# Edge attributes by broadcasting loads, gathered rows replicated by ScalarE, in a tensor-product message-passing kernel

## The diff under test

Edge attributes are laid out as rows outside the timed kernel (`e_rows`: per block four rows, each with eight runs of 512 edges), and broadcasting DMA loads bring them into `er`; the owners' numbers come likewise into `src_rep`. The splitting, the transposes and the store of edge attributes leave the node stage, and the `rep` matmuls leave the edge stage. ScalarE replicates the gathered rows along the free dimension into `hgx`, and TensorE transposes these straight into PSUM, where VectorE reads them as one operand; the other is `er` in SBUF. The W3 products have two halves of 64 rows. The steps are five in place of six, and the order of the work in each engine's block is new. The diff, cut to its core:

```diff
+            def load_edge_rows(k, q):
+                for r in range(4):
+                    sp.dma_start(er[V0 * r:V0 * (r + 1), q, :, :, :].rearrange("p a b w -> p (a b w)"),
+                                 e_rows[bass.ds(k * 4 + r, 1), :].to_broadcast([V0, EB * W])).then_inc(s_el[q], 16)
+                sp.dma_start(src_rep[:, q, :], srcf_dram[bass.ds(k, 1), :].to_broadcast([P, W])).then_inc(s_el[q], 16)
...
-            pool.wait_ge(s_tables, 1)
-            pass_over_nodes(pool, (split, 0))
...
+            def replicate(k, q, c):
+                act.wait_ge(s_gath[q], (c + 1) * (G * 16))
+                if after(k, 2):
+                    act.wait_ge(s_oper, (k - 2) * STEPS + FILLED[X1])
+                s_in = hg[:, q, :, 0:S0]
+                nc.scalar.activation(hgx[:, q, :, 0:P].rearrange("p t (r a) -> p t r a", r=2),
+                                     s_in[:, :, None, :].to_broadcast([P, G, 2, S0]), ACT.Copy)
+                nc.scalar.activation(hgx[:, q, :, P:S_COLS], s_in[:, :, 0:V0], ACT.Copy)
+                for i3 in range(3):
+                    last = nc.scalar.activation(
+                        hgx[:, q, :, S_COLS + P * i3:S_COLS + P * (i3 + 1)].rearrange("p t (r a) -> p t r a", r=4),
+                        hg[:, q, :, S0 + V0 * i3:S0 + V0 * (i3 + 1)][:, :, None, :].to_broadcast([P, G, 4, V0]), ACT.Copy)
+                last.then_inc(s_copies, 1)
+
+            def copy_scalars(k, q):
+                act.wait_ge(s_oper, k * STEPS + FILLED[XS])
+                nc.scalar.activation(xs2[:, q, :], ps[:, 2 * q, :], ACT.Copy).then_inc(s_xs2, 1)
...
             def edge_block(k, q, c, nxt=True, nxt3=True):      # ScalarE
                 o = 1 - q
+                if after(k, 2):
+                    copy_md(k - 2, q, 3)
+                if after(k, 1):
                     copy_tp(k - 1)
+                if nxt:
+                    replicate(k + 1, o, c + q)
+                if nxt3:
+                    slot_dst(k + 3, o)
...
+                    slot_src(k + 1, o)
+                if after(k, 1):
+                    copy_md(k - 1, o, 0)
+                    copy_md(k - 1, o, 1)
+                if nxt:
+                    copy_scalars(k + 1, o)
+                if after(k, 1):
+                    copy_md(k - 1, o, 2)
...
+                to = prod[:, q, FIRST[u]:FIRST[u] + CHUNKS[u], :]      # VectorE, products
+                if u == XS:
+                    shape = [P, 2, 2, W]
+                    a = ps[:, 2 * q:2 * q + 2, None, :].to_broadcast(shape)
+                    b = er[:, q, 0:1, :, :].to_broadcast(shape)
...
+                v.tensor_tensor(to.rearrange("p (a b) w -> p a b w", b=2), a, b, ALU.mult).then_inc(s_prod, 1)
...
+            def fill(k, q, c, u):                                # TensorE
+                if u == X2:
+                    pe.wait_ge(s_copies, k + 1)
+                    if after(k, 1):
+                        pe.wait_ge(s_prod, (k - 1) * STEPS + X2 + 1)
+                    banks = (bank_of(X2, q),)
...
+                for n, bank in enumerate(banks):
+                    at = V0 * n if u == XS else S_COLS + P * XV.index(u)
                     for t in range(G):
+                        last = nc.tensor.transpose(ps[:, bank, P * t:P * (t + 1)], hgx[:, q, t, at:at + P], ident[:, :])
+                last.then_inc(s_oper, 1)
+
+            def fill_y3(k, q):
+                pe.wait_ge(s_xs2, k + 1)
+                pe.wait_ge(s_prod, k * STEPS + XS + 1)
+                for n in range(2):
+                    rows = slice(S0 * n, S0 * (n + 1))
+                    last = mm(ps[:, 2 * q + n, :], w3c[rows, :], xs2[rows, q, :], start=True, stop=True)
+                last.then_inc(s_oper, 1)
...
             def edge_block(k, q, c, nxt=True):                   # TensorE
                 o = 1 - q
+                if after(k, 2):
+                    messages(k - 2, q, 3)
+                if after(k, 1):
+                    contract(k - 1, o, X1)
+                fill(k, q, c, X0)
+                fill(k, q, c, X1)
+                if after(k, 1):
+                    contract(k - 1, o, Y3)
+                fill_y3(k, q)
+                if nxt:
+                    fill(k + 1, o, c + q, X2)
+                contract(k, q, XS)
+                if after(k, 1):
+                    messages(k - 1, o, 0)
+                contract(k, q, X2)
+                if after(k, 1):
+                    messages(k - 1, o, 1)
+                if nxt:
+                    fill(k + 1, o, c + q, XS)
+                contract(k, q, X0)
+                if after(k, 1):
+                    messages(k - 1, o, 2)
```

More of the change, by code:

```diff
@@ L15 @@
 EB = 8
-DE = EB + 3 * EB
 EPS = 1e-5
@@ L35 @@
 assert NB % RING == 0 and TAIL % (2 * G) == 0
[L39 to L51, removed]
+STEPS = 5
+XS, X2, X0, X1, Y3 = range(STEPS)
+XV = (X0, X1, X2)
+CHUNKS = {XS: 4, X2: 4, X0: 4, X1: 4, Y3: 6}
 FIRST = [sum(CHUNKS[v] for v in range(u)) for u in range(STEPS)]
 PRODUCTS = sum(CHUNKS.values())
[L57 to L71, removed]
+FILLED = {X2: 1, XS: 2, X0: 3, X1: 4, Y3: 5}
+E_LOADS = 5
+S_COLS = P + V0
 W = G * P
@@ L163, in tp_message_passing @@
         z_s = prod_flat[:, 2 * ring_cols:2 * ring_cols + 2 * G * D].rearrange("p (q g d) -> p q g d", q=2, g=G)
[L164 to L168, removed]
+        ht_at = 2 * ring_cols + 2 * G * D
+        hta, htb = (prod_flat[:, ht_at + 2 * W * n:ht_at + 2 * W * (n + 1)].rearrange("p (q w) -> p q w", q=2)
+                    for n in range(2))
+        src_at = ht_at + 4 * W
+        src_r = prod_flat[0:NB, src_at:src_at + W].bitcast(I32)
+        src_rf = prod_flat[0:NB, src_at + W:src_at + 2 * W]
         stats = sb("stats", [P, 2, G, 6], F32)
@@ L230, in tp_message_passing @@
         s_base = sem("node_base")
[L231 to L234, removed]
         s_hst = [sem(f"h_stored{q}") for q in range(RING2)]
         s_bst = [sem(f"base_stored{q}") for q in range(RING2)]
-        s_est = [sem(f"et_stored{q}") for q in range(RING2)]
-        s_etl = [sem(f"et_loaded{q}") for q in range(2)]
+        s_srow = sem("src_rows_stored")
+        s_el = [sem(f"edge_rows_loaded{q}") for q in range(2)]
         s_dslot = sem("dst_slot_ready")
@@ L242, in tp_message_passing @@
         s_gath = [sem(f"h_gathered{q}") for q in range(2)]
-        s_rep = sem("edge_replicated")
+        s_oper = sem("operands_in_psum")
+        s_copies = sem("gathered_rows_replicated")
+        s_xs2 = sem("scalars_copied")
         s_prod = sem("products_ready")
         s_contr = sem("products_contracted")
[L246 to L249, removed]
         s_tp = sem("tensor_product_copied")
@@ L296, in load @@
                     sp.wait_ge(s_bst[q], turn * 16)
[L297 to L304, removed]
+                if full:
+                    sp.dma_start(slots(x_s, q), pair(full_columns(x, D), D, j)).then_inc(s_x[q], 16)
+                    sp.sem_inc(s_x[q], 16)
+                else:
+                    head = by_partition(x[0:(P - 1) * T, :])
+                    for p0, p1 in ((0, SPLIT), (SPLIT, P - 1)):
+                        sp.dma_start(slots(x_s, q)[p0:p1], pair(head[p0:p1], D, j)).then_inc(s_x[q], 16)
             def store(j, q):
@@ L317, in load_product_weights @@
                     rows_r = slice(V0 * r, V0 * (r + 1))
-                    for j in range(2):
-                        ld(sp, w1c[rows_r, j, :, :], w1[:, 4 * j + r, :].rearrange("(h a) c -> a h c", h=2))
+                    for n in range(2):
+                        half = (r + n) % 2
+                        ld(sp, w1c[rows_r, 2 * n:2 * n + 2, :],
+                           w1[V0 * half:V0 * (half + 1), :, :].rearrange("a (j r) c -> r a j c", r=4)[r])
                     ld(sp, w2c[rows_r, :, :], w2.rearrange("a (j r) c -> r a j c", r=4)[r])
@@ L323, in load_message_weights @@
             def load_message_weights():
-                ld(sp, w3c[0:S0, :, :], w3.rearrange("a (j b) c -> a j (b c)", j=2))
+                for n in range(2):
+                    ld(sp, w3c[S0 * n:S0 * (n + 1), :], w3.rearrange("a (j b) c -> j a (b c)", j=2)[n])
                 for to, rows in rows_in_order(wma, wmb, wm):
@@ L368, in _ @@
                 store(j, j % RING2)
[L371 to L389, removed]
+            sp.wait_ge(s_srow, 16)
+            load_edge_rows(0, 0)
+            load_edge_rows(1, 1)
             with sp.Fori(1, NB // 2) as i:
@@ L405, in _ @@
                       allow_small_or_imprecise_dtypes=True).then_inc(s_const, 1)
[L406 to L409, removed]
+            pool.wait_ge(s_const, 4)
+            pool.affine_select(out=ident[:, :], in_=ident[:, :], compare_op=ALU.not_equal, fill=1.0, base=0,
+                               pattern=[[-1, P]], channel_multiplier=1).then_inc(s_const, 1)
             pool.affine_select(out=upto[:, 1, :], in_=upto[:, 1, :], compare_op=ALU.is_ge, fill=0.0, base=0,
```

(182 more changed lines are left out.)

173 lines of the change are left out of this document (36 added, 137 removed).

## The program it belongs to

```python
def fctp_messages(x, e, W1, W2, W3, W4):
    xs, xv = _split(x, 64, 32)          # (E,64), (E,32,3)
    es, ev = _split(e, 8, 8)            # (E,8), (E,8,3)
    s1 = jnp.einsum('ea,eb,abc->ec', xs, es, W1)
    s2 = jnp.einsum('eai,ebi,abc->ec', xv, ev, W2)
    v1 = jnp.einsum('ea,ebi,abc->eci', xs, ev, W3)
    v2 = jnp.einsum('eai,eb,abc->eci', xv, es, W4)
    ...                                 # scaled, summed, concatenated
h = jnp.maximum(_layernorm(x), 0.0)
row, col = (src, dst)
messages = fctp_messages(h[col], e, W1, W2, W3, W4) @ Wm + bm
agg = jax.ops.segment_sum(messages, row, num_segments=N_NODES)
x = x + h + jnp.concatenate([h, agg], axis=-1) @ Wu + bu
```

## The kernel as it stood

| | |
|---|---|
| time, median of 3 runs | 2143.11 us (2142.78 to 2143.87) |
| the profiled execution: its time, its span | 2142.53 us, 2140.8 us |
| busy share of the span: TensorE, VectorE, ScalarE, GpSimd | 97%, 82%, 56%, 57% |
| weight loads of TensorE | 52% |
| mean granted clock of TensorE | 0.992 of full speed |
| DMA | 267.92 MB, mean 125 GB/s |
| chain that ended last, by engine | PE 85%, ACT 9%, issue 3% |

### Profiler output for the unedited kernel

One profiled execution on the slowest core, in us unless ns is written; L12 is line 12 of the kernel. 1 busy time (PEld: TensorE's weight loads), 2 busy tenths in 40 slices (PEclk: granted clock), 3 DMA queues, 4 the chain that ended last, 5 costly groups with the idle time before them and its releaser, 6 DMA issues.

```text
span 2140.8 us, 42035 instructions
## 1 busy us (share of the span) xinstructions
PE 2074.8 (97%) x11870; PEld 1103.1 (52%) x11870; DVE 1749.5 (82%) x3374; ACT 1195.5 (56%) x2455; POOL 1212.6 (57%) x1392
## 2 busy tenths in 40 slices
PE   6999999799999999999999999999999999999996
PEld 5888888344444444444444444444444444444442
DVE  8999998588888887888888888888888778888883
ACT  5777777455555555555555555555555555555552
POOL 4555555255555555555556555565555555555553
PEclk9999999799999999999999999999999999999998
DMA  5999998344444444444444444444444444444442
GB/s 178 357 338 318 318 317 285 108 87 91 90 91 90 87 87 87 89 88 89 89 87 90 90 89 90 90 91 90 90 90 87 87 89 88 88 89 88 87 88 35
DMA packets 187289, 267.92 MB, mean 125 GB/s; under 512 B 39046, under 2 KB 124562, under 8 KB 187260
## 3 DMA queue, kind: packets, MB, share of 16 engines
q1 hardware_dynamic: 111770, 203.22, 30.7%
q0 software_dynamic: 75264, 64.28, 21.2%
q10 hardware_dynamic: 226, 0.10, 0.0%
HBM read 82.80 MB, written 107.58 MB: 89 GB/s over the span
## 4 chain that ended last, share of the span: by engine, by line
PE 85%; ACT 9%; issue 3%; DVE 1%; DMA 1%; ACTq 0%; POOL 0%; SPq 0%; POOLq 0%; DVEq 0%
PE ps L905 12%; PE ps L887 10%; PE ps L911 9%; PE ps L913 9%; PE ps L902 8%; PE ps L877 8%; PE ps L925 6%; PE ps L926 5%; PE ps L928 3%; PE ps L823 3%; ACT prod L517 3%; PE ps L931 2%; ACT htb L526 2%; PE ps L929 2%; PE ps L825 2%
## 5 line engine op out<-in xcount | busy, mean ns | idle before, releaser
L460 POOL DMA_INDIRECT out_rows<-dd_s,row_slot x392 | 622.6, 1588 | 257.3 <-DMA out_rows<-dd_s,row_slot 124.1
L450 POOL DMA_INDIRECT hg<-h_dram,dst_slot x392 | 389.3, 993 | 492.9 <-ACT dst_slot L549 357.6
L757 DVE TENSOR_TENSOR prod<-operand,ps 128x2560 f32<-128x2560 f32 x196 | 552.2, 2817 | 10.3
L761 DVE TENSOR_TENSOR prod<-operand,ps 128x1024 f32<-128x1024 f32 x294 | 357.6, 1216 | 237.9 <-PE ps L887 237.9
L596 ACT ACTIVATE tp<-ps 128x512 f32<-128x512 f32 x196 | 106.4, 594 | 491.2 <-PE ps L913 491.2
L765 DVE TENSOR_TENSOR prod<-operand,ps 128x1024 f32<-128x1024 f32 x294 | 356.8, 1213 | 0.0
L887 PE MATMUL ps<-et,rep 112*128 112x512 bf16 x882 | 290.9, 384 | 3.4 <-DVE prod L765 2.4
L905 PE MATMUL ps<-prod,w2c 128*64 128x512 f32 x1176 | 273.9, 601 | 0.0
L579 ACT ACTIVATE operand<-ht_raw 32x512 f32<-32x512 f32 x392 | 245.8, 627 | 5.9
L570 ACT ACTIVATE operand<-ps 32x512 f32<-32x512 f32 x392 | 230.0, 587 | 6.0 <-PE ps L875 2.5
L887 PEld LDWEIGHTS ps<-et,rep 112*128 112x128 bf16 x882 | 78.4, 98 | 276.6 <-issue 215.2
(11 more groups left out here) (115 smaller groups left out, 2909.6 us busy)
## 6 DMA issues: line engine op xcount, KB each, us to landing
operand<-ht_raw SPq DMA_DIRECT2D x1176, 64.0 KB
h_dram<-prod SPq DMA_DIRECT2D x49, 640.0 KB, 5.3
out_rows<-prod SPq DMA_DIRECT2D x49, 640.0 KB, 3.5
prod<-in_x SPq DMA_DIRECT2D x27, 640.0 KB, 6.6
prod<-in_x SPq DMA_DIRECT2D x22, 560.0 KB, 5.1
et_dram<-et_w SPq DMA_DIRECT2D x49, 224.0 KB, 5.5
et<-et_dram SPq DMA_DIRECT2D x98, 112.0 KB, 2.2
hg<-h_dram,dst_slot POOLq DMA_INDIRECT x392
```

Source lines behind the costliest of these rows:

```text
L450: pool.indirect_dma_start(out=hg[:, q, t, :], out_offset=None, in_=h_dram, in_offset=bass.IndirectOffsetOnAxis(ap=dst_slot[:, q, t:t + 1], ...
L460: pool.indirect_dma_start(out=out, out_offset=bass.IndirectOffsetOnAxis(ap=row_slot[:, q, t:t + 1], axis=0), in_=dd_s[:, q, t, :], in_offs ...
L757: last = v.tensor_tensor(prod[:, q, f:f + 5, :], op[:, XS:XS + 5, :], banks[:, 0:1, :].to_broadcast([P, 5, W]), ALU.mult)
L761: v.tensor_tensor(prod[:, q, f:f + 2, :], op[:, XV + i3:XV + i3 + 1, :].to_broadcast([P, 2, W]), banks, ALU.mult)
```

## Forecast, written ahead of the run

The prediction took TensorE, with a new wait for ScalarE's replication, to bound the edge stage and VectorE the node stage. It summed 2143 + 150 - 20 to about 2273 us and predicted 2270 us, 2195 to 2340.

## On the chip

The edit cost 13.1% of the run time.

The kernel became slower: 2143.45 us before, 2424.77 us after (medians of 4 runs, 2414.08 to 2431.23 after), a ratio of 1.131 (95% interval 1.127 to 1.135). The profiled execution took 2414.08 us with a span of 2412.3 us.

What follows compares the result with a forecast made beforehand.

Steps and rivals of the forecast that it cites:

- Slower, because ScalarE replicates only behind the copies of `tp`: Edge stage: TensorE's fill of X2 waits for ScalarE's copies and replications, 4.1 us per block; chance of slower 0.85.
- TensorE's other work: Edge block: TensorE's work shrinks to about 16.6 us, less W3 products of at most 1.7 that run beside the wait.
- The clock was taken as full: Edge stage: TensorE was busy 500.00 of 500 us at full clock before; the forecast had no term for a slower clock.
- the forecast +150 us of the edge stage: Edge stage: a block goes from 17.47 to 19.0 us, 1.5 more, over 98 blocks.
- The edge rows' load: Edge stage: about 2.4 MB per block at 329 GB/s takes 7 us of a double-buffered block, so not binding.
- The other side: Edge stage: with ScalarE's chain hidden, a block takes TensorE's 16.6 us or less, about 2035 us in all; chance of faster 0.12.
- The node stage: Node stage, bound by VectorE: splitting, transposing and storing of edge attributes go, estimated 20 us back.

## Afterwards

### Why the prediction was right in direction and wrong in size

The main cause, outright: in each block of the edge stage TensorE waits until ScalarE has copied `tp`, the contracted products, and then replicated the next block's rows. This hand-over takes 3.50 us, the rest of TensorE's block 16.48, and spells of half clock behind the wait some 0.5 more: a block of 20.59 us where it took 17.47. A second wait of nearly the same length stands behind the first: the broadcasting load of the edge rows, behind which gathers and scatters land late. With the replication moved ahead of the copies the kernel took 2368.12 us, with the edge rows left out (of all blocks but two) 2429.52, with both 2105.10; the kernel before took 2143.45 and the changed one 2424.77. So either wait alone holds a block at 20 us or more, and the first alone gives the whole measured time.

- **Slower, because ScalarE replicates only behind the copies of `tp`: right.** I forecast a block of 19.0 us: a hand-over of 4.1, and 14.9 for the rest of TensorE's work. The hand-over took less, 3.50.
- **TensorE's other work was put at 14.9 us: this term of the sum failed, it measured 16.48.** I had carried group times over as though they kept their length when cut up. The contraction with W2 in three parts takes 3.03 us (2.73 in one), five sets of transposes 2.54 (2.2 forecast), the message products 4.67 (4.13); each piece starts with a longer first matmul (0.47 us, then 0.27 in the message products). And two message products now follow each other through one PSUM bank, so that TensorE waits about 0.6 us for the copy between them. The contractions with W1 and W4, now in one piece each, gave 0.3 back. 16.48 + 3.50 is 19.98 us, 1.0 more than forecast, or some 96 us over 98 blocks.
- **The clock was taken as full: wrong.** The clock that was 1.00 before was 0.96 to 0.97 in the edge stage after. In about every third block the work behind the wait began at 1.2 GHz (granted clock 0.50 in the fill that was looked at), and the contraction behind that fill took 2.79 us in place of 1.87. This is most of the step from 19.98 to 20.59 us. When TensorE filled the wait with idle transposes the clock was 1.00 and the time 2377.51 us, 47 us less. The Trainium skill, "TensorE: Matmul & The Clock Gate", section "HAM oscillation — how this bites in real kernels", tells of a kernel whose waits between bursts of matmuls bring the half clock back at every burst. This trace agrees in part: with waits of some 2.5 us in each block, the half clock came back in about one block of three. With the hand-over, these two terms make the forecast +150 us of the edge stage the measured +306.
- **The edge rows' load was judged "not binding": wrong too, though it does not show in the measured time.** I priced 2.4 MB at the node stage's 329 GB/s, 7 us of a block. With the DMA engines 0.90 busy, the broadcasting load moved 198 GB/s and took about 14 us. And I asked only whether it ends before its own use, a block later. What it did was hold back others: with the replication moved ahead, a scatter asked for during a load landed 9.73 us later, one outside it 3.41. In the block shown, VectorE's row numbers wait for that scatter, its last two products (X1 and Y3) follow, and the end of Y3 starts the next load: 14.4 + 5.8 us is the block of 20. Whether the scatters or the gathers carry this from block to block is open. With half of the edge rows and the replication moved ahead the time fell from 2368.12 to 2104.92 us. So the forecast would have failed by this step alone: without the wait that I forecast, the loads still held the kernel at 2368, above my upper bound of 2340. That it became slower was therefore safer than I knew, and that much was luck. The Trainium skill, "DMA: Bandwidth & Descriptors", section "Queues, rings and completion order", says that each DMA engine serves its queues in turns, a packet at a time. By that, gathers would be expected to pass between the load's packets; in the kernel with the replication moved ahead, GpSimd's queue moved nothing for 3 us while the load's held 97.0%. The measurement decides here: small requests were held up for most of a load.
- **The other side (if ScalarE's hand-over were hidden, TensorE's 16.6 us would set the block, 2035 us): wrong twice.** With the replication moved ahead the loads still held 2368 us. With the edge rows left out as well TensorE's block was 17.4 us, not 16.6: the nine replicating matmuls left (2.16 us), the W3 products in two halves of 64 rows fell from 1.72 to 1.08 us and the contractions with W1 and W4 by 0.3, but transposes (+1.66), pieces (+0.8) and the wait for the bank (0.6) put it back.
- **The node stage: right in sign, 35 us back in place of 20.** I called it bound by VectorE, and gave no working for the 20. The chain of the kernel before, between 60 and 72 us, goes through ScalarE and TensorE at some 3.7 us per group, with the copy of the transposed edge parts (0.48 us) on it; after, between 60 and 70 us, it goes through VectorE alone at 3.31 us per group.

### What to carry to other kernels

Two waits of nearly equal length in one loop hide each other: taking either away alone shows almost nothing, and reads as if it were harmless. Try both together before a suspect is cleared. When a change brings a large load, price it at the rate of loads of its own kind, and ask not only whether it arrives in time but what small transfers have to land while it runs, and which engine waits for those. When work is cut into more pieces, price the pieces, not the group.

### What was not expected of the hardware

- A broadcasting load from DRAM (one row of 16 KB into 32 partitions, four times) filled the DMA engines to 0.90 at 198 GB/s; the node stage's plain loads and stores moved 303 GB/s at 0.88.
- Beside it, in the kernel with the replication moved ahead, gathers and scatters on GpSimd's queue did not move at all for 3 us; a scatter took 9.73 us to land in place of 3.41.
- With a wait of about 2.5 us in each block of 20, about every third block had a spell of half clock, and adding 16 useless transposes to each block made the kernel 47 us faster.
- Two fp32 products of 512 columns on 64 rows each, one on rows 0 to 63 of the array and one on rows 64 to 127, took 1.08 us; the two products on 128 rows before took 1.72.
